# Attention, layer norm and feed-forward on one core: splitting probability tiles one by one where a column block begins, and scaling the first feed-forward rows later

### What does this kernel compute?

```python
# x: 8 x 1024 x 512, 16 heads of 32
h = layernorm(x)
q, v, k = (h @ Wqvk) split in three, by heads
scores = causal(q @ k.T) / sqrt(512)
x1 = x + layernorm((softmax(scores) @ v) @ Wo)
hidden = layernorm(x1) @ W1 + b1
imag = w_imag * sin(theta + 0.1 * hidden)
act = relu(hidden + (cos(theta) * w_real + sin(theta) * w_imag) * imag * 0.1)
out = x1 + layernorm(act @ W2 + b2)
```

### Which lines change?

The function `is_single` makes the steps with j < 2 of every block single, as those on the diagonal already are. So steps 2, 3, 6, 7, 12 and 13 of a unit, three pairs before, are copied and subtracted one by one; steps 8 and 9, 14 and 15, 16 and 17 stay pairs. The scaling of the first feed-forward rows moves from slot 14 of the last unit to drain slot 2, and their four transposes from drain slots 1 to 4 to drain slots 4 to 7. Output tiles 3 and 4 of the last batch element use the two PSUM banks of the even score buffer, tile 5 the bank `a_pwo`, and tiles 6 and 7 the two banks of the even score buffer again; before, tiles 5 and 6 used the banks of the odd one. The first feed-forward matmuls wait for what now uses their banks.

```diff
--- before.py
+++ after.py
@@ -119,7 +119,14 @@
 STEPS = [(c, j) for c in range(NC) for j in range(TQ * (c + 1))]
 NS = len(STEPS)
 
-SPLIT_OF = [sum(1 for cc, jj in STEPS[:k] if jj >= TQ * cc or jj % 2) for k in range(NS)]
+
+def is_single(c, j):
+
+
+    return j >= TQ * c or j < 2
+
+
+SPLIT_OF = [sum(1 for cc, jj in STEPS[:k] if is_single(cc, jj) or jj % 2) for k in range(NS)]
 SPLITS = SPLIT_OF[-1] + 1
 LAST_OF_C = [max(k for k, (c, _j) in enumerate(STEPS) if c == cc) for cc in range(NC)]
 UNITS = GROUPS
@@ -157,7 +164,7 @@
 
 
 WO_AT_LAST = [10, 15, 20, 21, 25, 26, 28, 29]
-OWN_BANK = {3: 0, 4: 1, 5: 2, 6: 3}
+OWN_BANK = {3: 0, 4: 1, 6: 0, 7: 1}
 WO_STATS, WO_OUT, WO_STORE = GROUPS, GROUPS + 4, GROUPS + 5
 LAST_PARTS, LAST_STATS, LAST_OUT, LAST_STORE = 2, 2, 3, 4
 ROOT_STEPS = 8
@@ -1064,10 +1071,11 @@
 def attention_phase(nc, x, weights, units, feed, qk_parts, v_parts, x1, b2):
     PR, HR, YR = 10, 10, TPC
 
-    FEED_LOAD, FEED_STATS, FEED_SCALE = 0, 6, 14
-
-
-    FEED_TURN = {NS + 1 + n: n for n in range(KT)}
+
+    FEED_LOAD, FEED_STATS, FEED_SCALE = 0, 6, NS + 2
+
+
+    FEED_TURN = {NS + 4 + n: n for n in range(KT)}
 
     LIFT = 8 * math.log(2)
     CONST = 1
@@ -1155,7 +1163,7 @@
         def halves_at(k):
 
             c, j = STEPS[k]
-            if j >= TQ * c:
+            if is_single(c, j):
                 return 1
             return 2 * (j % 2)
 
@@ -1241,12 +1249,11 @@
 
             def project(i, before, b, t, g, stage, parity):
                 n = QT * (i + b) + t
-                if g == 0 and stage is DRAIN and t in OWN_BANK:
+                if g == 0 and stage is DRAIN and t in (3, 4):
                     pe.wait_ge(exp_done, NS * UNITS * BATCH)
-                    if OWN_BANK[t] >= 2:
-                        pe.wait_ge(feed.tr_lo, OWN_BANK[t] + 1)
-                elif g == 0 and stage is DRAIN and t > max(OWN_BANK):
-                    wait(pe, y_done, n + min(OWN_BANK) - t)
+                elif g == 0 and stage is DRAIN and t > 4:
+
+                    pe.wait_ge(y_done, n - 2)
                 elif g == 0:
                     wait(pe, y_done, n)
                 if g == 0 and t % TQ == 0:
@@ -1563,12 +1570,13 @@
             run_all(run)
 
 
+
         turned_last = (released, work_before(BATCH, DRAIN) + len(DRAIN.work))
         tiles = QT * (BATCH - 1)
         attended = Attended(pv_done, NS * UNITS * BATCH,
-                            [turned_last, turned_last, (y_done, tiles + 4), (y_done, tiles + 5)],
-                            [(y_done, tiles + 6), (y_done, tiles + 7), (o_done, NC * UNITS * BATCH),
-                             (y_done, tiles + 8)])
+                            [turned_last, turned_last, (y_done, tiles + 7), (y_done, tiles + 8)],
+                            [(feed.tr_lo, KT), (feed.tr_lo, KT), (o_done, NC * UNITS * BATCH),
+                             (y_done, tiles + 6)])
         return Phase(sync, gpsimd, vector, scalar, tensor), attended
```

### What does the profiler show before the change?

How to read it: one execution, slowest core, us unless ns; L and a number is a source line. 1 busy time by engine, 2 the same in 40 slices (tenths; PEclk the granted TensorE clock), 3 DMA queues, 4 the chain that set the end, 5 groups by cost and what they waited for, 6 DMA issues and landing times.

```text
span 3253.6 us, 72496 instructions
## 1 busy us (share of the span) xinstructions
PE 3124.1 (96%) x30020; PEld 1831.8 (56%) x30020; DVE 2331.3 (72%) x4747; ACT 2054.9 (63%) x2453; POOL 1283.4 (39%) x586
## 2 busy tenths in 40 slices
PE   7999999999999999999999899999999999999998
PEld 3444444777777777777777644444444444444443
DVE  5655546788888888888888756666666666666665
ACT  2223333999999999999999745554555555555543
POOL 1000000999999999999999800000000000000000
PEclk9999999999999999999999899999999999999999
DMA  4564853222222222222222230000000000000000
GB/s 150 192 212 138 265 190 125 59 62 81 81 81 81 81 80 81 81 80 81 80 81 76 64 136 26 27 27 26 26 26 26 26 25 12 15 26 26 26 26 26
DMA packets 194193, 246.16 MB, mean 76 GB/s; under 512 B 16960, under 2 KB 135936, under 8 KB 191872
## 3 DMA queue, kind: packets, MB, share of 16 engines
q1 hardware_dynamic: 193920, 242.25, 23.9%
HBM read 148.87 MB, written 92.80 MB: 74 GB/s over the span
## 4 chain that ended last, share of the span: by engine, by line
PE 80%; DVE 9%; POOL 5%; ACT 3%; issue 2%; DMA 1%; SPq 0%; ACTq 0%; POOLq 0%
PE f_py L1925 20%; PE f_ph L1902 20%; PE q_pm L903 15%; PE a_acc L1305 6%; PE a_pst L1276 5%; PE a_pw L311 5%; POOL a_prob_lo L1532 4%; PE a_pwo L1258 4%; DVE u_mx L330 4%; ACT a_prob_hi L1369 2%; PE a_pst L1281 1%; ACT a_prob L1359 1%; PE a_pw L316 1%; PE f_ph L1887 1%; PE q_pt L893 1%
## 5 line engine op out<-in xcount | busy, mean ns | idle before, releaser
L1532 POOL TENSOR_TENSOR a_prob_lo<-a_prob,a_prob_hi 128x2048 f16<-128x2048 f32 (+2 forms) x448 | 1190.3, 2691 | 110.6 <-ACT a_prob_hi L1369 110.3
L330 DVE TENSOR_REDUCE u_mx<-a_pw 128x1 f32<-128x512 f32 x1184 | 745.3, 657 | 143.4 <-PE a_pw L316 83.7
L1359 ACT ACTIVATE a_prob<-a_pst,a_lift,w_exp_scale 128x1024 f32<-128x1024 f32 (+1 forms) x640 | 705.8, 1125 | 104.8 <-PE a_pst L1276 44.0
L1925 PE MATMUL f_py<-f_w,f_act 128*128 128x512 f16 x3048 | 699.4, 379 | 2.9 <-DMA f_w<-w_parts 1.5
L1369 ACT ACTIVATE a_prob_hi<-a_prob 128x2048 f16<-128x2048 f32 (+2 forms) x448 | 587.0, 1310 | 0.0
L1859 ACT ACTIVATE f_hidden_work<-f_ph,w_turn,w_fold 128x512 f32<-128x512 f32 x256 | 199.2, 778 | 598.8 <-PE f_ph L1902 598.2
L1305 PEld LDWEIGHTS a_acc<-u_vt,a_prob_hi 128*128 128x128 f16 x9216 | 423.8, 96 | 141.9 <-POOL a_prob_lo L1532 58.5
L241 POOL TENSOR_TENSOR s_ve<-s_mv,s_eps 128x4 f32<-128x4 f32 x31 | 8.8, 284 | 1237.7 <-DVE s_mv L227 1237.7
L1925 PEld LDWEIGHTS f_py<-f_w,f_act 128*128 128x128 f16 x3048 | 297.6, 98 | 350.4 <-DVE f_act L1767 4.1
L1276 PE MATMUL a_pst<-u_qp,u_kp 98*128 98x256 f16 (+1 forms) x2560 | 461.8, 262 | 30.2 <-ACT a_prob L1359 27.5
L1305 PE MATMUL a_acc<-u_vt,a_prob_hi 128*128 128x33 f16 x9216 | 448.1, 178 | 40.5 <-POOL a_prob_lo L1532 27.9
(11 more groups left out here) (197 smaller groups left out, 4069.2 us busy)
## 6 DMA issues: line engine op xcount, KB each, us to landing
qk_parts<-q_stage SPq DMA_DIRECT2D x128, 256.0 KB, 3.5
u_qp<-qk_parts SPq DMA_DIRECT2D x192, 128.0 KB, 2.9
u_kp<-qk_parts SPq DMA_DIRECT2D x192, 128.0 KB, 3.3
v_parts<-q_vstage SPq DMA_DIRECT2D x16, 1056.0 KB, 5.3
u_vt<-v_parts SPq DMA_DIRECT2D x32, 528.0 KB, 4.1
q_x<-in_L_attn_h_dram SPq DMA_DIRECT2D x16, 1024.0 KB, 9.9
q_raw<-in_L_ffn_W_dram SPq DMA_DIRECT2D x16, 1024.0 KB, 7.8
u_xr<-in_L_attn_h_dram SPq DMA_DIRECT2D x64, 256.0 KB, 3.1
```

The lines of the kernel that those rows point to most:

```text
L330: dve.tensor_reduce(out, src[:, 0:n * len(heads)].rearrange("p (h n) -> p h n", n=n), AX_X, ALU.max).then_inc(units.released, 1)
L1359: act.activation(prob[:, k % PR, :, off:QC], pst[:, k % 2, :, off:QC], ACT.Exp, scale=exp_scale, bias=lift[:, :]).then_inc(exp_done, 1)
L1532: pool.tensor_tensor(prob_lo[:, first % HR:first % HR + steps, :, off:QC], prob[:, first % PR:first % PR + steps, :, off:QC], prob_hi[:, f ...
L1925: last = pe.matmul(py[:, t, :], act_r[:, f % AR, b, t * P:(t + 1) * P], w2_of(a, f), start=(f == 0 and j == 0), stop=(f == NF - 1 and j == ...
```

### How fast was the old version?

| what | value |
|---|---|
| median of 3 runs | 3253.97 us (3252.93 to 3256.59) |
| profiled execution | 3255.36 us |
| its span | 3253.6 us |
| TensorE busy | 3124.1 us, 96% of the span |
| attention's exponentials run from | 563.2 us to 1858.8 us of the span |
| in 1000 to 1400 us: TensorE, ScalarE, GpSimd, VectorE busy | 376.08, 365.27, 364.04, 345.17 us |
| scaling of a 128x512 tile of rows into `s_work` (L234), 64 of them | 540 / 544 / 4308 ns (least, median, most) |
| output projections behind the last unit, last tile's `s_x` ready | 1885.23 us |
| first feed-forward output matmul (L1925) starts | 1891.84 us |

### Faster or slower?

About level: a run takes 0.27% less time than it did.

The kernel after takes 3244.84 us in the median of 12 runs (3244.0 to 3247.8), against 3254.15 us before: 9.3 us less, a ratio of 0.9973 with a 95% interval of 0.9966 to 0.9980. One of the 12 runs of the kernel before took 6275.79 us; the others took 3251.4 to 3256.6 us. The forecast was 3234 us, with a range of 3217 to 3249 us. So the time fell and lies inside the range, but it fell by less than half of the 20 us forecast.

What follows compares the result with a forecast made beforehand. The prediction took TensorE as the fullest engine through attention, held up by stalls. It summed 14 us from the splits and 6 us from the end of attention to 20 us, forecasting 3234 us, range 3217 to 3249 us.

Steps and rivals of the forecast that it cites:

- 14 us from the splits: Attention phase: single steps remove 20 of TensorE's 26.8 us wait for low halves, 6 us return as later exponentials, 14 us won.
- 6 us from the end of attention: End of attention: scaling feed-forward rows in the drain removes TensorE's 8.39 us stall, less 2.2 us and bank waits: 6 us won.
- The wait for the low halves: At products after a block's beginning: a pair's first low half is ready some 2 us sooner, so 20 of 26.8 us go.
- The cost side: Over 96 pairs, single steps add 0.19 us a pair on GpSimd and 0.23 us on ScalarE, about 18 and 22 us.
- The step that failed: In attention, of 20 us won on TensorE's wait for low halves, only 6 us come back, as later exponentials.
- 2.2 us: In the drain: the four scalings take 0.54 us each, so 2.2 us of VectorE's time comes back there.

### Why was the prediction wrong in size: the wait that went uncovered VectorE's chain?

**Main cause.** The change wins 9.3 us (3254.15 to 3244.84 us), not the 20 us forecast (14 us from the splits and 6 us from the end of attention), because in the attention phase the wait that the single splits remove stood in front of another one, for VectorE. TensorE waited 26.5 us for GpSimd's low halves (the differences that it subtracts, `a_prob_lo`) before and 4.1 us after, but its wait for VectorE's row maxima rose from 15.7 to 26.8 us and one of 8.5 us for the normalised tile appeared. The 30 of the 32 attention units between VectorE's 4th and 124th normalisation of a block (its reciprocals) went from 1213.24 to 1210.40 us only. With each of VectorE's maxima taken over half of its columns in both kernels, the same splits won 26.7 us there (1194.91 to 1168.20 us).

**The wait for the low halves: right.** The prediction held that GpSimd idled because the first step of a pair waits for the second, and that the low halves would be there in time once split. The wait for them fell by 22.4 us, where 20 us was forecast. GpSimd's idle time stands before its subtractions of pairs alone, in both kernels, which fits. But it was not removed with half of the pairs: it fell only from 99.2 to 82.3 us. Over the 30 units it fell by 15.9 us, which is the 13.0 us that GpSimd's busy time grew (1115.1 to 1128.1 us) and the 2.8 us that the units became shorter. So GpSimd still idles, at fewer places, and what the split gave is the earlier low half.

**The cost side: right, and off the path.** ScalarE's copies cost 0.21 us more a pair, near the 0.23 us forecast, and GpSimd's subtractions 0.19 us, as forecast. With ScalarE's added time given back by narrower copies the kernel took 3244.94 us, no less. In that run ScalarE's idle time before exponentials rose by 19.3 us, which is where it went.

**The step that failed.** The prediction said that of the 20 us won on the low halves 6 us would come back, and as waits for exponentials. In total these did not grow (25.1 to 24.5 us); 19.6 us came back at VectorE, for which the sum had no term. Within the waits for exponentials 18.2 us went at the wide score products and 17.7 us came at the narrow ones of a block's last step. The same move stands in the pair of kernels with halved maxima (over the 30 units, 18.8 to 2.2 us and 4.4 to 23.2 us), where the splits won 26.7 us, so it is not what took the gain. The trace of the kernel before had the missing term: TensorE already waited 15.7 us for the maxima, and VectorE was busy for 86% of the phase. The place is to be seen in the timelines, start and duration, with TensorE's idle time and its releaser in brackets. Before, at the first products of a new block:

```profile
1014.26 0.22 PE L1305 MATMUL a_acc<-u_vt,a_prob_hi 128*128 128x33 f16 x2 [0.28 <-POOL a_prob_lo L1532]
```

After, at the same products, and at the next score piece:

```profile
1012.32 0.20 PE L1312 MATMUL a_acc<-u_vt,a_prob_hi 128*128 128x33 f16 x2 [0.21 <-DVE a_o L1418]
1013.20 0.39 PE L318 MATMUL a_pw<-u_kp,u_qp 96*128 96x512 f16 x1 [0.42 <-DVE u_mx L337]
```

and what VectorE did in the kernel after up to there:

```profile
1010.13 0.68 DVE L337 TENSOR_REDUCE u_mx<-a_pw 128x1 f32<-128x512 f32 x1
1010.73 0.41 DVE L1425 CAST a_oT<-a_pw 128x256 f16<-128x256 f32 x1
1011.17 0.42 DVE L1427 TENSOR_TENSOR a_oT<-a_pw,a_oT 128x256 f16<-128x256 f32 x1
1011.52 0.20 DVE L1416 RECIPROCAL a_rden<-a_acc 128x8 f32<-128x8 f32 x1
1011.75 0.42 DVE L1418 TENSOR_TENSOR a_o<-a_acc,a_rden 128x256 f32<-128x256 f32 x1
1012.09 0.20 DVE L1463 TENSOR_SCALAR a_root<-a_root 128x1 f32<-128x1 f32 x1
1012.33 0.21 DVE L1466 TENSOR_SCALAR a_root<-a_root 128x1 f32<-128x1 f32 x1
1012.46 1.91 DVE L337 TENSOR_REDUCE u_mx<-a_pw 128x1 f32<-128x512 f32 x3
```

No gap stands in VectorE's rows. Where a block ends, it has to copy out the turned tile, normalise the block and reduce three pieces in a row. TensorE can't write a block's first product before the last block is normalised, nor a third piece before the first is reduced, since `a_pw` has two banks. Where before it stood 0.28 us for the low halves at these products and not at all at the score piece, it now stands 0.21 us and 0.42 us for that chain. In the chain of work that ended last, over 1000 to 1160 us, the maxima's share rises from 11.3% to 16.4%.

**The end of attention: right in size.** The prediction gave 6 us for moving VectorE's scaling of the first feed-forward rows behind the last unit, where GpSimd no longer subtracts beside it and TensorE no longer waits for a normalisation behind it. Alone that change took the kernel from 3255.24 to 3248.87 us, 6.4 us less. TensorE's stall behind the scalings fell from 8.39 to 1.71 us, and the four scalings from 10.75 to 1.89 us. From the last of the 128 reciprocals to the first output matmul the drain took 21.3 us instead of 20.3 us (1860.44 to 1881.75 us, and 1871.54 to 1891.84 us), so about 1 us was given back in the drain, where the prediction had 2.2 us.

**What the sum missed: the parts overlap.** The prediction added both parts. But the single splits alone already took the kernel to 3246.79 us, 8.5 us less, of which only 2.9 us fell in the 30 units. Another 5.1 us fell between there and the first output matmul of the feed-forward, 3.8 us of them in the same stall, 4.57 us long in that run. Alone the parts win 8.5 and 6.4 us, together 9.3 us.

**What stays open.** The two reliefs were of very unequal size. Over the 30 units the narrower copies took 19 us from ScalarE's busy time, and the halved maxima took 238 us from VectorE's (1039 to 801 us; 686 to 423 ns for a 512-column maximum). The runs show that the splits' gain comes once VectorE is lighter and that ScalarE's added time cost nothing; how much a larger relief of ScalarE would give was not tried. GpSimd's added 0.19 us a pair was given back in no run; against it stands only that TensorE's waits for GpSimd are down to 4.1 us. Some 25 us of TensorE's waits for exponentials stand in both kernels, and why they moved to a block's last step is not shown. Nor is it shown why TensorE's busy time for the same products falls with the halved maxima, by 11.6 us with the pairs (1138.8 to 1127.2 us) and by another 8.5 us with the splits.

### What carries over to other kernels?

A wait's total is not an estimate of what its removal wins: before counting it, look at what the engine would have met next, above all at an engine that runs without a gap through the same stretch. Here VectorE, with 86% mean busy time and none free where the wait stood, took 19.6 of 22.4 us. The total is no upper bound either: before the change TensorE waited 15.7 us for the maxima, and halving them alone made the 30 units 18.3 us shorter (1213.24 to 1194.91 us). And where two parts of a change touch one stall, don't add up what each wins alone: here 8.5 and 6.4 us made 9.3 us.

### What did the runs show of the hardware?

**VectorE's scaling of f32 rows in SBUF and GpSimd's subtraction take turns, one instruction at a time.** In the kernel before each of the four scalings in the last unit ended 0.28 to 0.29 us behind the end of a subtraction of GpSimd. Its timeline has:

```profile
1844.23 4.26 POOL L1532 TENSOR_TENSOR a_prob_lo<-a_prob,a_prob_hi 128x2048 f16<-128x2048 f32 x1
...
1848.45 4.25 POOL L1532 TENSOR_TENSOR a_prob_lo<-a_prob,a_prob_hi 128x2048 f16<-128x2048 f32 x1
1848.70 4.28 DVE L234 TENSOR_SCALAR s_work<-s_x,s_mv,s_rstd 128x512 f32<-128x512 f32 x1
```

The subtraction of 1848.45 us ends at 1852.70 us and the scaling at 1852.98 us; the median scaling of this kernel takes 544 ns. With the splits alone, the last two scalings ran beside subtractions of half the size:

```profile
1841.09 2.31 POOL L1536 TENSOR_TENSOR a_prob_lo<-a_prob,a_prob_hi 128x1024 f16<-128x1024 f32 x1
1841.33 2.35 DVE L238 TENSOR_SCALAR s_work<-s_x,s_mv,s_rstd 128x512 f32<-128x512 f32 x1
```

The longest scaling was 2355 ns there instead of 4308 ns, which is why the splits shortened the stall: a scaling that starts right behind the start of a subtraction takes about as long as the subtraction, at both sizes. GpSimd, which works on without a break, is hardly slowed (4.26 and 4.25 us against 4.08 us in the mean, 2.31 us against 2.14 us).

The Trainium skill has this rule on its page "SBUF — State Buffer", section "Who interferes with whom": VectorE in a mode that uses two ports contends with GpSimd, and "Whoever issues first gets the shared pair for the whole instruction". By that rule, the trace agrees: 4.28 us behind a subtraction of 4.25 us. Which mode the scaling ran in, no row shows.

**It works in the other direction too.** In the kernel after, while the four scalings ran in the drain (1856.07 to 1857.96 us), GpSimd's two tiny operations on 128x1 took 0.40 and 0.82 us:

```profile
1856.23 0.40 POOL L1547 TENSOR_TENSOR a_root<-a_mv,w_wo_eps 128x1 f32<-128x1 f32 x1
1856.71 0.82 POOL L1549 TENSOR_TENSOR a_root<-a_root,s_half 128x1 f32<-128x1 f32 x1
...
1858.92 0.19 POOL L1547 TENSOR_TENSOR a_root<-a_mv,w_wo_eps 128x1 f32<-128x1 f32 x1 [1.38 <-DVE a_mv L1436]
1859.19 0.56 POOL L1549 TENSOR_TENSOR a_root<-a_root,s_half 128x1 f32<-128x1 f32 x1
```

The same two took 0.19 and 0.56 us right after. With the pairs put back, the two beside the scalings took 0.40 and 0.82 us again. So, in this kernel, the scaling is best put where GpSimd has nothing long to do: the four took 1.89 us there in place of 10.75 us.
